# Experts selected on logits in two parts, and scatters of a group at three places of the step loop

### What does this kernel compute?

```python
gate_logits = jnp.einsum('bnd,de->bne', x, gate_w)
gate_probs = jax.nn.softmax(gate_logits, axis=-1)
top_k_probs, top_k_idx = jax.lax.top_k(gate_probs, 2)
top_k_weights = top_k_probs / jnp.sum(top_k_probs, axis=-1, keepdims=True)
comb = jnp.sum(one_hot(top_k_idx, E) * top_k_weights[..., None], axis=2)
h = gelu(jnp.einsum('bnd,edf->benf', x, w1))
output = jnp.einsum('bne,bend->bnd', comb, jnp.einsum('benf,efd->bend', h, w2))
```

### What does the change do?

Before, VectorE subtracts each token's largest logit, ScalarE exponentiates all 8, VectorE normalises them to probabilities and picks the two largest; all of that is done in the step with u = 1, and the slots follow in the step with u = 3. After, the two largest are picked among the logits themselves at the end of the step with u = 0 (13 operations), ScalarE exponentiates only the gap between the two, and VectorE makes the two weights from it at the end of the step with u = 1 (6 operations). TensorE's ranking moves from u = 2 to u = 1, and the slots to u = 2. The scatters of tiles 0 and 1 of a group move from u = 3 to u = 2, those of tiles 2 and 3 from the next group's u = 0 to two places in u = 3, on either side of GpSimd's part of the weights. In the last group those of tiles 2 and 3 already stood in u = 3.

```diff
@@ attention_steps
-                step(s, s % UNROLL, s // UNROLL - 2 if s > 2 * UNROLL and s % UNROLL > 0 else None)
+                step(s, s % UNROLL, s // UNROLL - 2 if s >= 2 * UNROLL else None)
@@ GpSimd, step
-                if grp is not None and u == 3:
-                    pool.wait_ge(xn2_ready, (grp + 1) * GT)
+                if grp is not None and u == 2:
+                    pool.wait_ge(xn2_ready, min(s - GT, NT))
                     pool.wait_ge(slots_ready, grp + 1)
                     pool.wait_ge(row_meta, grp * 2 + 2)
...
                     scatter(0, grp)
                     scatter(1, grp)
-                    if grp == NT // GT - 1:
-                        scatter(2, grp)
-                        scatter(3, grp)
-                if u == 0 and s >= 3 * GT:
+                if grp is not None and u == 3:
                     pool.wait_ge(xn2_ready, min(s - GT, NT))
-                    scatter(2, s // GT - 3)
-                    scatter(3, s // GT - 3)
+                    scatter(2, grp)
                 if live(s):
                     pool.wait_ge(w_scaled, s + 1)
...
+                if grp is not None and u == 3:
+                    pool.wait_ge(xn2_ready, min(s - GT + 1, NT))
+                    scatter(3, grp)
@@ ScalarE, step
                 if grp is not None and u == 1:
-                    act.wait_ge(route_done, grp * 26 + 2)
-                    act.activation(rt["exp"][:, :, :], rt["shift"][:, :, :], ACT.Exp).then_inc(exp_ready, 1)
+                    act.wait_ge(gap_ready, grp + 1)
+                    act.activation(rv["odds"][:, :], rv["gap"][:, :], ACT.Exp).then_inc(exp_ready, 1)
@@ TensorE, step (the ranking)
-                if grp is not None and u == 2:
+                if grp is not None and u == 1:
                     pe.wait_ge(pick_ready, grp + 1)
@@ VectorE
-            def shift_logits(g, t0):
-                dve.wait_ge(logit_sb, t0 + GT)
-                lg = logit[:, at(t0, GT), :]
-                dve.tensor_reduce(rv["max"][:, :], lg, AX.X, ALU.max).then_inc(route_done, 1)
-                dve.wait_ge(route_done, g * 26 + 1)
-                dve.tensor_tensor(rt["shift"][:, :, :], lg, wide(rv["max"][:, :]), ALU.subtract).then_inc(route_done, 1)
@@ select_experts
-                dve.wait_ge(exp_ready, g + 1)
-                done(dve.tensor_reduce(V["sum"][:, :], R["exp"][:, :, :], AX.X, ALU.add))
-                done(dve.reciprocal(V["rsum"][:, :], V["sum"][:, :]))
-                done(dve.tensor_tensor(R["p"][:, :, :], R["exp"][:, :, :], wide(V["rsum"][:, :]), ALU.mult))
-                done(dve.tensor_reduce(V["m1"][:, :], R["p"][:, :, :], AX.X, ALU.max))
-                done(dve.tensor_tensor(R["eq"][:, :, :], R["p"][:, :, :], wide(V["m1"][:, :]), ALU.is_equal))
+                dve.wait_ge(logit_sb, t0 + GT)
+                done(dve.tensor_reduce(V["m1"][:, :], lg, AX.X, ALU.max))
+                done(dve.tensor_tensor(R["eq"][:, :, :], lg, wide(V["m1"][:, :]), ALU.is_equal))
...
+                if g > 0:
+                    dve.wait_ge(exp_ready, g)
+                dve.tensor_tensor(V["gap"][:, :], V["m2"][:, :], V["m1"][:, :], ALU.subtract).then_inc(gap_ready, 1)
...
                 dve.tensor_tensor(pick16[:, :, :], oh1, oh2, ALU.add).then_inc(pick_ready, 1)
-                done(dve.tensor_tensor(V["ws"][:, :], V["m1"][:, :], V["m2"][:, :], ALU.add))
-                done(dve.reciprocal(V["rws"][:, :], V["ws"][:, :]))
-                for c, m in enumerate(("m1", "m2")):
-                    done(dve.scalar_tensor_tensor(out=comb[:, c, :], in0=V[m][:, :], scalar=gffn[:, 0:1],
-                                                  in1=V["rws"][:, :], op0=ALU.mult, op1=ALU.mult))
-                dve.tensor_tensor(R["w1"][:, :, :], oh1, wide(comb[:, 0, :]), ALU.mult).then_inc(share_done, 1)
-                dve.tensor_tensor(R["w2"][:, :, :], oh2, wide(comb[:, 1, :]), ALU.mult).then_inc(share_done, 1)
+            def share_out(g, t0):
+                dve.wait_ge(exp_ready, g + 1)
+                done(dve.tensor_scalar(V["ws"][:, :], V["odds"][:, :], 1.0, None, ALU.add))
+                done(dve.reciprocal(V["rws"][:, :], V["ws"][:, :]))
+                dve.tensor_scalar(comb[:, 0, :], V["rws"][:, :], gffn[:, 0:1], None, ALU.mult).then_inc(first_share, 1)
+                done(dve.scalar_tensor_tensor(out=comb[:, 1, :], in0=V["odds"][:, :], scalar=gffn[:, 0:1],
+                                              in1=V["rws"][:, :], op0=ALU.mult, op1=ALU.mult))
+                dve.tensor_tensor(R["w1"][:, :, :], oh1, wide(comb[:, 0, :]), ALU.mult).then_inc(share_done, 1)
+                dve.tensor_tensor(R["w2"][:, :, :], oh2, wide(comb[:, 1, :]), ALU.mult).then_inc(share_done, 1)
@@ give_slots
-                dve.wait_ge(s_ps, min(t0 + 2 * UNROLL + 2, NT))
+                dve.wait_ge(s_ps, min(t0 + 2 * UNROLL + 1, NT))
@@ VectorE, step
-                if grp is not None and u == 3:
-                    give_slots(grp, s - (2 * UNROLL + 3))
-                if grp is not None and u == 1:
-                    shift_logits(grp, s - (2 * UNROLL + 1))
+                if grp is not None and u == 2:
+                    give_slots(grp, grp * GT)
...
+                if grp is not None and u == 0:
+                    select_experts(grp, grp * GT)
                 if grp is not None and u == 1:
-                    select_experts(grp, s - (2 * UNROLL + 1))
+                    share_out(grp, grp * GT)
```

More of the change, by code:

```diff
@@ L19 @@
 MASKED = -1.0e30
+TAKEN = -1.0e30
 UNROLL = 4
@@ L174, in flamingo_moe_block @@
         rt = {n: sb("rt_" + n, [P, GT, E], F32) for n in
-              ("shift", "exp", "p", "eq", "c", "p2", "rank", "s1", "s2", "w1", "w2")}
+              ("eq", "c", "rest", "rank", "s1", "s2", "w1", "w2")}
         rv = {n: sb("rv_" + n, [P, GT], F32) for n in
-              ("max", "sum", "rsum", "m1", "f1", "m2", "f2", "ws", "rws")}
+              ("m1", "f1", "m2", "f2", "gap", "odds", "ws", "rws")}
         chosen = sb("chosen", [P, 2, NT, E], BF16)
@@ L279, in flamingo_moe_block @@
         route_done = sem("route_done")
+        gap_ready = sem("gap_ready")
         exp_ready = sem("exp_ready")
@@ L300, in flamingo_moe_block @@
         share_done = sem("share_done")
+        first_share = sem("first_share")
         row_meta = sem("row_meta")
@@ L939, in _ @@
             dve.wait_ge(qb_done, 1)
-            SELECT = 20
+            SELECT = 11
+            SHARE = 14
+            ROUTE = 20
             def wide(v):
                 return v.rearrange("p (t o) -> p t o", o=1).broadcast_to([P, GT, E])
-            def shift_logits(g, t0):
-                dve.wait_ge(logit_sb, t0 + GT)
-                lg = logit[:, at(t0, GT), :]
-                dve.tensor_reduce(rv["max"][:, :], lg, AX.X, ALU.max).then_inc(route_done, 1)
-                dve.wait_ge(route_done, g * 26 + 1)
-                dve.tensor_tensor(rt["shift"][:, :, :], lg, wide(rv["max"][:, :]), ALU.subtract).then_inc(route_done, 1)
             def select_experts(g, t0):
                 R, V = rt, rv
-                base = g * 26
-                n = 2
+                base = g * ROUTE
+                n = 0
                 def done(ins):
@@ L966, in after @@
                     dve.wait_ge(route_done, base + n)
+                lg = logit[:, at(t0, GT), :]
                 dsc = desc[:, :].rearrange("p (o e) -> p o e", o=1).broadcast_to([P, GT, E])
@@ L970, in select_experts @@
                 oh2 = chosen[:, 1, at(t0, GT), :]
-                dve.wait_ge(exp_ready, g + 1)
-                done(dve.tensor_reduce(V["sum"][:, :], R["exp"][:, :, :], AX.X, ALU.add))
+                dve.wait_ge(logit_sb, t0 + GT)
+                done(dve.tensor_reduce(V["m1"][:, :], lg, AX.X, ALU.max))
                 after()
-                done(dve.reciprocal(V["rsum"][:, :], V["sum"][:, :]))
-                after()
-                done(dve.tensor_tensor(R["p"][:, :, :], R["exp"][:, :, :], wide(V["rsum"][:, :]), ALU.mult))
-                after()
-                done(dve.tensor_reduce(V["m1"][:, :], R["p"][:, :, :], AX.X, ALU.max))
-                after()
-                done(dve.tensor_tensor(R["eq"][:, :, :], R["p"][:, :, :], wide(V["m1"][:, :]), ALU.is_equal))
+                done(dve.tensor_tensor(R["eq"][:, :, :], lg, wide(V["m1"][:, :]), ALU.is_equal))
                 after()
@@ L989, in select_experts @@
                 after()
-                done(dve.scalar_tensor_tensor(out=R["p2"][:, :, :], in0=oh1, scalar=-2.0, in1=R["p"][:, :, :],
+                done(dve.scalar_tensor_tensor(out=R["rest"][:, :, :], in0=oh1, scalar=TAKEN, in1=lg,
                                               op0=ALU.mult, op1=ALU.add))
                 after()
-                done(dve.tensor_reduce(V["m2"][:, :], R["p2"][:, :, :], AX.X, ALU.max))
+                done(dve.tensor_reduce(V["m2"][:, :], R["rest"][:, :, :], AX.X, ALU.max))
                 after()
```

(38 more changed lines are left out.)

### What did one profiled run look like?

One profiled execution on the slowest core, in us unless ns is written; L12 is line 12 of the kernel. 1 busy time (PEld: TensorE's weight loads), 2 busy tenths in 40 slices (PEclk: granted clock), 3 DMA queues, 4 the chain that ended last, 5 costly groups with the idle time before them and its releaser, 6 DMA issues.

```text
span 463.7 us, 10378 instructions
## 1 busy us (share of the span) xinstructions
PE 368.3 (79%) x3458; PEld 322.9 (70%) x3458; DVE 271.8 (59%) x692; ACT 191.5 (41%) x348; POOL 177.6 (38%) x258
## 2 busy tenths in 40 slices
PE   0634886988788698810799999999999999999990
PEld 0524775877677577710599998999989998877770
DVE  1279876798997998772355555544444455543320
ACT  1355867685676575200333333333333333132210
POOL 7238325445484576375002223333322222241221
PEclk9965959586686669555599999999999999999996
DMA  5997980000021021134302222223333322231201
GB/s 175 317 376 251 364 283 11 13 13 13 12 84 47 0 72 60 46 118 165 94 26 47 47 47 47 47 49 52 56 55 62 49 36 36 36 59 26 24 13 23
DMA packets 31143, 38.84 MB, mean 84 GB/s; under 512 B 3435, under 2 KB 27960, under 8 KB 31096
## 3 DMA queue, kind: packets, MB, share of 16 engines
q1 hardware_dynamic: 22856, 28.38, 19.3%
q0 software_dynamic: 7248, 9.72, 11.7%
q10 hardware_dynamic: 992, 0.09, 0.2%
HBM read 25.28 MB, written 12.90 MB: 82 GB/s over the span
## 4 chain that ended last, share of the span: by engine, by line
PE 59%; DVE 17%; issue 8%; POOL 5%; DMA 4%; ACT 3%; SPq 1%; POOLq 0%; DVEq 0%; ACTq 0%
PE pS L873 24%; PE pP L892 22%; PE pO L732 4%; POOL W L513 3%; DVE mx L1107 2%; DMA prob<-in_v_b 2%; POOL token_rows L485 2%; DVE prob L1114 2%; PE pT L798 2%; DVE qT L1174 1%; ACT W L585 1%; DVE xn L1062 1%; PE pP L723 1%; PE pO L850 1%; PE pO L787 1%
## 5 line engine op out<-in xcount | busy, mean ns | idle before, releaser
L540 POOL DMA_INDIRECT out<-rows,blk_tok x39 | 60.9, 1563 | 179.6 <-ACT rows L661 150.7
L873 PE MATMUL pS<-probT,W 128*128 128x256 f16 (+1 forms) x1104 | 116.3, 261 | 0.0
L873 PEld LDWEIGHTS pS<-probT,W 128*128 x1104 | 98.7, 99 | 14.8 <-issue 0.7
L892 PE MATMUL pP<-W,hidS 128*128 x936 | 105.9, 273 | 3.4 <-issue 2.9
L892 PEld LDWEIGHTS pP<-W,hidS 128*128 128x128 f16 x936 | 90.8, 98 | 15.0 <-issue 4.3
L1266 DVE CAST hidS<-prob 128x512 f16<-128x512 f32 x78 | 33.6, 431 | 96.7 <-PE pP L892 78.6
L513 POOL TENSOR_TENSOR W<-W 128x256 f16<-128x256 f32 x80 | 54.4, 713 | 71.7 <-ACT W L639 71.6
L652 ACT ACTIVATE prob<-pS 128x512 f32<-128x512 f32 x78 | 46.7, 598 | 60.4 <-PE pS L873 60.4
L1268 DVE TENSOR_TENSOR hidS<-prob,hidS 128x512 f16<-128x512 f32 x78 | 54.0, 693 | 2.7
L661 ACT ACTIVATE rows<-pP,blk_w 128x256 f32<-128x256 f32 x39 | 16.8, 472 | 93.2 <-PE pP L892 93.2
L732 PE MATMUL pO<-vbd,probT 128*128 128x51 f32 (+1 forms) x320 | 50.6, 318 | 0.0
(11 more groups left out here) (170 smaller groups left out, 379.7 us busy)
## 6 DMA issues: line engine op xcount, KB each, us to landing
W<-in_w SPq DMA_DIRECT2D x16, 1024.0 KB, 5.9
rows<-token_rows SPq DMA_DIRECT2D x39, 132.5 KB, 2.5
X<-in_x SPq DMA_DIRECT2D x4, 512.0 KB, 10.7
out<-X SPq DMA_DIRECT2D x16, 128.0 KB, 1.7
token_rows<-W SPq DMA_DIRECT2D x8, 132.5 KB, 3.0
out<-rows,blk_tok POOLq DMA_INDIRECT x39, 3.9
token_rows<-rows,sloti POOLq DMA_INDIRECT x32, 2.6
prob<-in_wkT SPq DMA_DIRECT2D x1, 256.0 KB
```

Of the source, the lines that this page charges most:

```text
L540: pool.indirect_dma_start(out=out[:, :], out_offset=bass.IndirectOffsetOnAxis(ap=blk_tok[:, n:n + 1], axis=0), in_=yb[:, i % 2, h, :], in_ ...
L873: mm = pe.matmul(hbank[s % NS][:, m * w:(m + 1) * w], We[:, at(e), k, ws, f * P:(f + 1) * P].rearrange("p o n -> p (o n)"), xT[:, xp, k, : ...
L892: mm = pe.matmul(ybank[i % 2][:, h * D:(h + 1) * D], hidS[:, s % NS, hp, m * w + h * P:m * w + (h + 1) * P], We[:, at(e), 2 + f // (KF // ...
```

### How fast was the old version?

| what | value |
|---|---|
| time, median of 3 (lowest to highest) | 461.39 us (459.45 to 462.69) |
| profiled execution: its time, its span | 465.59 us, 463.7 us |
| VectorE busy from 90 to 132 us (42 us) | 38.54 us |
| TensorE busy there, granted clock | 34.63 us, 0.71 |
| GpSimd busy there | 21.98 us |
| VectorE, TensorE, GpSimd busy from 198 to 223 us (25 us) | 11.86, 1.11, 14.66 us |
| TensorE busy from 223 to 463 us (240 us) | 225.75 us |

### What happened to the run time?

Run time went up by 1.7%.

| | before | changed |
|---|---|---|
| median (lowest to highest) | 461.49 us (459.45 to 462.69) | 467.96 us (466.61 to 470.78) |
| ratio, 95% interval | | 1.0166 (1.0114 to 1.0218) |
| profiled execution: time, span | 465.59, 463.7 us | 468.22, 466.3 us |

The changed kernel is slower by 6.5 us. The two profiled spans differ by 2.6 us only, because before's traced execution was 4 us above its median, and part of that lies ahead of step 8, where nothing is changed: VectorE's maximum of step 8 stands at 92.00 us, in the changed trace at 89.55. So the traces are compared from that maximum on, to the first load of a block of rows (219.62 and 223.00 us): 127.62 us before, 133.45 after, 5.8 us more. The rest, 243 to 244 us of expert layers, is the same.

The account below looks back on a forecast made before the run. VectorE, with short TensorE waits, was taken to bound the attention steps, GpSimd's scatters the drain. Gaining 2.6 us less 1.4 left about 1.2 in the attention steps, near zero in the drain: 460.2 us, between 456.8 and 463.8.

Parts of the forecast that it names:

- Four operations of VectorE fewer per group: Attention steps: 23 VectorE operations per group become 13 and 6, saving 1.3 us for each of groups 0 and 1, 2.6 together.
- The lost overlap beneath the selection: Attention steps: TensorE no longer works beneath the 13 operations; half of a 1.45 us wait charged per group, 1.4 us in all.
- The scatters move a step earlier at no cost: Attention steps: the sum of 2.6 us gained less 1.4 lost has no charge for the scatters' earlier places.
- the rival: The forecast's strongest way to a slower kernel, 466.5 us; slower by over 1% had chance 0.09.
- Group 2's scatters end near 203 us: Drain: group 2 scatters a step earlier, GpSimd free by about 203 us; group 3's slots come near 206, gain near zero.
- The last logits come about 2 us later: Drain: selection ahead of the last tile's maximum costs 2.9 us, less 0.4; logits-to-slots shrinks from 6.6 to 5.5 us.
- The strongest way to a slower kernel: Group 2's scatters delay GpSimd's last-tile deviation, overlap lost in full in three groups, plus 2.9 us: 466.5 us; over 1% slower 0.09.

Follow-up runs that it names:

- the first experiments: Changed kernel with scatters back (461.92 us), scatters behind the deviation (462.27) or next tile normalised first (462.87); kernel before with new arithmetic alone (458.85); before 462.53.

### Why was the prediction wrong?

The forecast was 460.2 us, in a range of 456.8 to 463.8; measured were 467.96 and, timed again, 468.01 us, against 461.5 and 462.0 before. **The main cause is that the new places put two operations, for which other engines wait in every step, behind longer work than there was time for.** GpSimd's inverse deviation came too late behind the scatters, and VectorE waited for it 1.42, 1.93, 1.41 and 2.37 us, where before it had not waited at all from step 8 on; VectorE's normalisation of the next tile came behind the 13 operations of the selection, and TensorE waited for it (3.17 us in step 9), so that VectorE then waited for the attention values (2.23 us in each of steps 9 and 13, against 1.45 and 2.10 before). With the scatters put behind the weights and the deviation, everything else as changed, the kernel took 462.3 us; with the next tile normalised ahead of the selection instead, 462.9; with both, 461.0. Taken one after the other, the new arithmetic in the old steps gained 3.7 us (462.5 to 458.9), the new steps of selection, weights, ranking and slots cost some 3 (to 461.9), and the new steps of the scatters some 6 (to 468.0).

Point by point:

- *Four operations of VectorE fewer per group gain 2.6 us.* Right in kind, and a little small: the new arithmetic alone, in the old steps, took 458.85 us against 462.53, a gain of 3.7 us. In its trace the selection and weights of group 0 took 6.3 us against 7.5 with the shift before, 1.2 us less, near the 1.3 forecast per group; the sum counted two of the four groups.
- *The lost overlap beneath the selection costs half of a 1.45 us wait per group, 1.4 us in all.* The mechanism was right, the size too small. With the scatters left in their old steps, the new steps of selection, weights, ranking and slots cost some 3 us (458.9 to 461.9); that includes the selection ahead of the last tile's maximum, which the forecast had put at near zero in the drain. The wait that was charged grew by only 0.9 us in all, from 1.45 to 2.23 and from 2.10 to 2.23 us. Normalising the next tile first gave 5.1 us back (468.0 to 462.9), more than the move had cost, and the older waits at those two places are gone in its trace, too. TensorE stood for 3.17 of the 3.6 us that the 13 operations took (97.05 to 100.61 us).
- *The scatters move a step earlier at no cost; only the rival lets them hold up a deviation, that of the last tile.* This is the step that failed, and the largest term. The sum put the scatters' new steps at nothing in the attention steps: it had no term for what stands behind them in GpSimd's program, nor for how much time is left there. GpSimd had room on average (busy for 21.98 of 42 us), but in the steps with scatters ahead of it its deviation had been ready only 0.1 to 1.1 us before VectorE came to it, and the scatters of tiles 0 and 1 now start right behind its double share of the weights. Putting only the scatters back at their old places gave 461.9 us, and leaving them in the new steps but behind the weights and the deviation gave 462.3. So the price of their places was some 6 us. The edit put the weights, for which ScalarE waited 2.35 and 1.85 us, ahead of the scatters as well, so that their share isn't shown apart.
- *Group 2's scatters end near 203 us, so GpSimd is free when group 3's slots come.* They began at 195.10 us instead of 196.68 and ended at 206.5, hardly earlier; GpSimd was free all the same, since the slots came only at 209.29 us. The wait did change sides, from GpSimd to VectorE (2.91 us idle), as forecast.
- *The last logits come about 2 us later, and from there to the slots it takes 5.5 instead of 6.6 us.* The second half was right: 5.25 us. The first was too small: counted from the maximum of step 8, the last logits came 8.1 us later (114.49 against 106.40 us). The selection ahead of the last maximum was as long as forecast (2.6 us measured, 2.9 forecast), but the deviation's 2.37 us came on top in the same step, and the losses of steps 12 to 15 (4.0 us) ahead of it. The drain behind the logits gave 2.3 us back.
- *The strongest way to a slower kernel: group 2's scatters hold up the deviation of the last tile, and the lost overlap counts in full, 466.5 us.* It named the two right causes, and slower by over 1% got a chance of 0.09. It came near the measured time by luck in part: it saw the hold-up in one of the four steps in which it came, and the sizes that are stated (three waits of 1.45 us and the 2.9 us, less the 2.6 gained) already make 466.0, so that it got half a microsecond.

It stays open how the two losses overlap when both are there, and what share TensorE's clock has in them (0.62 of full speed from 132 to 174 us in the changed kernel, 0.70 or more before and with either mending).

### What carries over to other kernels?

Before a slow item is moved in an engine's program, look at what stands behind it there, and how early that was ready until now: a short operation that another engine awaits in every step goes first, and the scatters behind it (the same scatters in the same steps cost some 6 us ahead of the weights and a 0.8 us operation, and nothing that could be measured behind them). The same holds for a serial string of small operations: first hand the next engine its work, then run the string. And a change that mixes cheaper arithmetic with a new order is best priced as two: the arithmetic alone was 3.7 us faster than the kernel before and is the part to keep; the order took that and more.

### What did the runs show that was not expected?

Some of VectorE's small operations with two inputs in SBUF, the on-chip memory, took up to four times as long while GpSimd computed. The same operation of the slots, in the changed kernel, during GpSimd's eight pieces of the weights (110.67 to 115.76 us) and in the drain, where GpSimd stands:

```profile
111.42 0.59 DVE L1057 TENSOR_TENSOR rt_s<-rt_rank,chosen 128x32 f32<-128x32 f32 x1
111.94 0.70 DVE L1058 TENSOR_TENSOR rt_s<-rt_rank,chosen 128x32 f32<-128x32 f32 x1
112.68 0.19 DVE L1060 TENSOR_REDUCE slot<-rt_s 128x4 f32<-128x32 f32 x1
...
208.42 0.19 DVE L1057 TENSOR_TENSOR rt_s<-rt_rank,chosen 128x32 f32<-128x32 f32 x1
208.53 0.18 DVE L1058 TENSOR_TENSOR rt_s<-rt_rank,chosen 128x32 f32<-128x32 f32 x1
```

The reduction between them, with one input, keeps its 0.19 us. The Trainium skill, "SBUF — State Buffer", section "Who interferes with whom", says that a VectorE instruction with two SBUF inputs contends with a GpSimd instruction that reads SBUF, and one with a single input, outside some faster modes, doesn't. The rows shown agree, 0.59 and 0.70 us against 0.19 and 0.18. Two others of the same stretch stand apart: the addition of the two weight arrays, with two inputs in SBUF, kept its 0.18 us (at 113.17), and the conversion of the slots to integers, with one, took 0.64 us against 0.17 in the drain; whether it ran in such a mode isn't shown. In the changed kernel the slots of groups 0 and 1 fall beside such pieces and take 3.35 us (110.56 to 113.91) and 3.33 us, against 1.51 us in the drain (207.78 to 209.29) and 1.95 us for group 0 before. That part was not tried by itself.

All eight executions of the changed kernel took between 466.2 and 470.8 us. The kernel before went from 458.4 to 465.8 us in 31 executions beside the first experiments, mostly the shorter the higher their mean granted clock (458.43 us at 0.863, 463.25 at 0.836, 465.77 at 0.833).
